# Scans on the unscaled input, both through the token product, and later constants, in an eight-core audio tower

## The chip, the cores and the metric

The kernel runs on the 8 cores of one Trainium2 chip, one sample of the batch on each core, with the same program on every core and nothing exchanged between them. The metric is the time of the slowest core in device microseconds.

## The reference

x is (8, 128, 750): sample, channel, token. What is computed for each sample:

```python
# tokens
fwd = ewma(x over tokens)            # carry = 0.1*x + 0.9*carry, the first value is x itself
bwd = ewma(x over tokens, reversed)  # and reversed back
h = ((fwd + bwd) * 0.5) @ W.T + b    # 750 x 256
# layer 0
h = h + attention(layernorm(h))      # 16 heads of 16, causal, softmax, @ Wo
h = h + experts(layernorm(h))        # top-1 of 8: its own norm, scale and bias, 64 hidden, gelu, W2 + b2
# layer 1
h = h + attention_rotary(layernorm(h))
h = h + int8_product(layernorm(h))   # rows and rhs rounded to int8, product scaled back
```

## The kernel before

The 750 tokens are six blocks of 125 rows, taken in three parts of two blocks (`blocks_of(p)`). The work is cut into steps, such as ("tok", p), ("stats", n, p), ("xt", n, p), ("qk", layer, w, p), ("max", layer, round, unit) or ("b2",). `all_steps` (from line 165) says what each step needs. `program` plans them on a model of the engines with the costs of `WORK` (lines 122 to 138) and the earliest times of `FROM` (line 145): whenever an engine is free it takes the ready step with the longest way behind it. The outcome is a written order for each engine, `ORDER`, which the engine walks from first to last. Engines process their instructions in order, so a step that waits for a load holds up all that stands behind it on its engine. The times of the plan are not those of the chip; only its order is used.

The head goes like this. SyncE issues twelve loads (L579) on one queue: x, first (the token weights and an identity), b_tok, w_qvk, causal, misc (constants, among them the bias b_2 of the experts), and then w_o0, w1, w2, rhs, w_qkv and w_o1. GpSimd (POOL) fills constants (L960 to L976), the largest the rows of ones of `kp[1]` (L973). VectorE (DVE) does the step "scan": it multiplies x by 0.05 (L1026), two end columns by 0.5 (L1027), runs the forward and the backward scan (L1030, L1031), copies the end columns (L1033, L1034) and adds both scans in three parts (L1037), each of which lets TensorE (PE) go on with ("tok", p) (L637): two blocks of 125 tokens by the 256 columns of w_tok, one matmul each, which the profile records as two. Products go through a ring of two PSUM buffers, so the third token product waits until the first is used.

Next on DVE is "b2" (L1044 to L1056): it waits for misc and splits b_2 into three bf16 parts, which the experts' second product (`w2`) uses far behind. Then come the token sums (L1065, res = product + b_tok), the statistics of the first normalisation (L1076, L1080), POOL's reciprocal root (`root`, L994 to L999), ScalarE's (ACT) normalisation (L865), PE's transposes (L620), ACT's copy (L858), PE's products with w_qvk (L653), and a split of each result into three bf16 parts by ACT and DVE (L858, L1093, L1104). SyncE writes each part to HBM ("out", L584), waits for that and reads it back as strips of heads ("strips", L593, twelve transfers for a part of the tokens). The search for row maxima (`max_`, PE L693, DVE L1120 and L1123) needs the strips. The row shifts go through the same queue (L598). POOL's step "prepare" waits for causal and misc and casts two constants (L980, L982). The rest of the kernel is attention, experts, attention again and the int8 product, mixed by the plan.

Of the kernel before, what the change touches and what calls it, by code (L numbers as in the profile page):

```python
# [18 lines left out]
F32 = mybir.dt.float32  # L19
BF16 = mybir.dt.bfloat16  # L20
ALU = mybir.AluOpType
ACT = mybir.ActivationFunctionType
AX = mybir.AxisListType

CORES, C_IN, T = 8, 128, 750
D, H, DH = 256, 16, 16
E, HID = 8, 64
TB = 125
NT = T // TB
NP = 3  # L30
BP = NT // NP
# [4 lines left out]
ALPHA = 0.1  # L36
# [78 lines left out]
def max_work(layer, r, u):  # L115
# [4 lines left out]


WORK = {
    "scan": [("DVE", 4.3)], "prepare": [("POOL", 2.5)], "b2": [("DVE", 3.6)],
    "bias1": [("PE", 0.4), ("DVE", 0.1), ("POOL", 2.0)],
    "rhs": [("DVE", 4.8)], "rhsturn": [("PE", 0.3), ("ACT", 0.5)], "rhsscale": [("PE", 0.3), ("ACT", 0.3)],
    "tok": [("PE", 1.0), ("DVE", 0.6)], "stats": [("DVE", 0.95), ("POOL", 1.35)], "apply": [("ACT", 1.0)],
    "xt": [("PE", 0.5), ("ACT", 0.5)],
    "qk": lambda layer, w, p: [("PE", (1.85, 0.5)[layer]), ("ACT", 0.5), ("DVE", 0.6)],
    "mid": [("ACT", 0.55)], "low": [("DVE", 0.6)], "out": [("SP", 0.47)],
# [12 lines left out]
FIRST = {"shift": 100, ("scores", 0): 20, ("stats", 4): 30, ("values", 1): 10, ("max", 0): 10, "w1": -10,  # L142
         "stats": 20, "store": 5, "low": 20, ("turn", 0): 20, ("v", 0): -10}

FROM = {"scan": 3.7, "prepare": 9.0, "b2": 9.0, "bias1": 30.0, "rhs": 140.0, "w2": 30.0}


def blocks_of(p):
    return range(BP * p, BP * (p + 1))
# [94 lines left out]
def program():  # L244
# [46 lines left out]
    def ready(s, i):  # L291

        at = [FROM.get(s[0], 0.0)]
        if before[s] is not None:
# [66 lines left out]
def tower(nc, x, first, b_tok_in, wqvk_in, causal_in, misc_in, wo0_in, w1_in, w2_in, wqkv_in, wo1_in, rhs_in, out):  # L361
    ctx = ExitStack()
    with ctx:
        def sb(name, shape, dt=F32):
            return ctx.enter_context(nc.sbuf_tensor(name, shape, dt))

        def sem(name):
            return ctx.enter_context(nc.semaphore(name))
# [6 lines left out]
        w_tok, identf = w_first[:, 0:D], w_first[:, D:D + 128]  # L375
        b_tok = sb("b_tok", [TB, D])
# [39 lines left out]
        res = sb("res", [TB, NT, D])  # L416
        stats = sb("stats", [TB, NT, 6])
# [8 lines left out]
        parts = [[sb(f"parts{w}_{i}", [128, 3, KC, TP], BF16) for i in range(2)] for w in range(2)]  # L426
# [20 lines left out]
        fwd, bwd = (hidden[:, i * T:(i + 1) * T] for i in range(2))  # L447
        b_2r = hidden[:, 2 * T:2 * T + D]
        b_2c = hidden[:, 2 * T + D:2 * T + D + D // 2].bitcast(BF16)

        xin, xs = (parts[w][0][:].rearrange("p q c t -> p (q c t)").bitcast(F32) for w in range(2))
        ends = sb("ends", [128, 2])
        lgm = sb("lgm", [TB, 2, NT])
        sel = sb("sel", [TB, NT, E])
        mk = sb("mk", [TB, NT, 128], BF16)
# [16 lines left out]
        s_b2 = sem("b2_split")  # L472
        s_scaled = sem("w1_scaled")
        s_zeroed = sem("sums_zeroed")
        s_xs = sem("x_scaled")
        s_scan = sem("scanned")
        s_ewma = sem("ewma_ready")
        s_stats = [sem(f"norm{n}_stats") for n in range(5)]
        s_mv = [sem(f"norm{n}_moments") for n in range(5)]
        s_veps = [sem(f"norm{n}_veps") for n in range(5)]  # L480
# [26 lines left out]
        def need(eng, semaphore, n):  # L507

            if n > 0:
                eng.wait_ge(semaphore, n)  # L510

        def reads(steps):

            at = {}
            for s in steps:
                i, n = PLACES[s]
                at[i] = max(at.get(i, 0), n + 1)
            return at
# [6 lines left out]
        def take(eng, s, *results):  # L525

            i, n = PLACES[s]
            at = reads(results)
            at[i] = max(at.get(i, 0), n)
            for j, k in at.items():  # L530
                need(eng, done[j], k)
            return bank[i]

        def filled(ins, s):
            ins.then_inc(full[PLACES[s][0]], 1)

        def await_full(eng, s):
            i, n = PLACES[s]
            eng.wait_ge(full[i], n + 1)
            return bank[i]  # L540

        def consumed(ins, s):
            ins.then_inc(done[PLACES[s][0]], 1)
# [9 lines left out]
        def tokens(p):  # L553
            return slice(p * TP, (p + 1) * TP)
# [57 lines left out]
        def _(pe):  # L612
            mm = nc.tensor.matmul
# [15 lines left out]
                filled(last, s)  # L629

            def tok(s, p):
                o = take(pe, s)
                if p == 0:
                    pe.wait_ge(s_load["first"], 16)
                pe.wait_ge(s_ewma, p + 1)
                for j, t in enumerate(blocks_of(p)):
                    last = mm(o[0:TB, j * D:(j + 1) * D], fwd[:, t * TB:(t + 1) * TB], w_tok, start=True, stop=True)  # L637
                filled(last, s)

            def xt_(s, n, p):  # L640
# [194 lines left out]
            def ffn(s, p):  # L835
                o = take(pe, s, ("qt", p), *[("rhsturn",)] * (p == 0))
                for j in range(BP):
# [3 lines left out]
                filled(last, s)  # L841

            walk("PE", {"tok": tok, "xt": xt_, "qk": qk, "v": v, "bias1": bias1, "max": max_, "shift": shift, "scores": scores,
                  "values": values, "turn": turn, "ao": ao_, "wo": wo, "logit": logit, "mask": mask, "w1": w1, "w2": w2,
                  "qktok": qktok, "rhsturn": rhsturn, "rhsscale": rhsscale, "qt": qt, "ffn": ffn})
# [170 lines left out]
        def _(dve):  # L1016
            v = nc.vector
# [4 lines left out]
            def scan(s):  # L1022

                dve.wait_ge(s_load["x"], 16)
                dve.wait_ge(s_const, 1)
                v.tensor_scalar(xs, xin, ALPHA * 0.5, None, ALU.mult)  # L1026
                v.tensor_scalar(ends[:], xin[:, 0::T - 1], 0.5, None, ALU.mult).then_inc(s_xs, 1)  # L1027
                dve.wait_ge(s_xs, 1)
                factor = decay[:].broadcast_to([128, T - 1])
                v.tensor_tensor_scan(fwd[:, 1:T], factor, xs[:, 1:T], ends[:, 0:1], ALU.mult, ALU.add)  # L1030
                v.tensor_tensor_scan(bwd[:, 0:T - 1][:, ::-1], factor, xs[:, 0:T - 1][:, ::-1],  # L1031
                                     ends[:, 1:2], ALU.mult, ALU.add)
                v.tensor_copy(fwd[:, 0:1], ends[:, 0:1])  # L1033
                v.tensor_copy(bwd[:, T - 1:T], ends[:, 1:2]).then_inc(s_scan, 1)  # L1034
                dve.wait_ge(s_scan, 1)
                for p in range(NP):
                    v.tensor_tensor(fwd[:, tokens(p)], fwd[:, tokens(p)], bwd[:, tokens(p)], ALU.add).then_inc(s_ewma, 1)  # L1037

            def b2(s):

# [17 lines left out]
            def part(buffer, p):  # L1058
                return buffer[:, BP * p:BP * (p + 1), :]

            def tok(s, p):
                o = await_full(dve, s)
                if p == 0:
                    dve.wait_ge(s_load["b_tok"], 16)
                consumed(v.tensor_tensor(part(res, p), o[0:TB, :].rearrange("p (t d) -> p t d", t=BP),  # L1065
                                         b_tok[:].unsqueeze(1).broadcast_to([TB, BP, D]), ALU.add), s)

            def stats_(s, n, p):

# [181 lines left out]
            def store(s, p):  # L1251
                await_done(dve, ("ffn", p))
                v.tensor_tensor(part(res, p), part(res, p), part(xh, p), ALU.add).then_inc(s_out, 1)

            load()
            walk("DVE", {"scan": scan, "b2": b2, "tok": tok, "stats": stats_,
                  "wo": lambda s, layer, t: add_to_res(s, t), "w2": add_to_res, "qk": qk, "low": low, "bias1": bias1,
                  "max": max_, "turn": turn, "logit": gate, "qktok": qktok, "rhs": rhs, "quant": quant, "ffn": ffn,
# [72 lines left out]
```

## Time and profile before

| what | us |
|---|---|
| median of 3 runs | 352.52 |
| lowest and highest | 350.73, 353.45 |
| span of the profiled execution, slowest core (7) | 349.1 |
| spans of the other cores | 340.7 to 349.0 |
| busy on core 7: PE, DVE, ACT, POOL | 263.7, 208.6, 170.4, 61.5 |

The profiled execution's own device time is not among the times shown; its span is, and the median of the runs stands 3.4 us above it. The profile is of one execution with all cores. Times in it count from the first instruction. "PE L637 MATMUL x8" in a timeline is eight records in a row; the number ahead of the engine is the time they cover together, and the bracket says how long the engine had been idle and what ended that.

### The profile page before, as it was taken

Reading aid. Unit: us, or ns where it says so; the run is one execution under the profiler, and the core shown is the slowest. Engines: PE = TensorE matmul, PEld = TensorE weight load, DVE = VectorE, ACT = ScalarE, POOL = GpSimd, SP = SyncE. Lnnn points to the kernel's source line nnn. Section 1 sums busy time; section 2 is a strip of 40 time slices with the busy share of each in tenths; the row PEclk is TensorE's granted clock in tenths of the full one; section 3 lists DMA queues with packets and bytes.
Section 4 is the critical chain, followed back from the end, with each engine's and each line's share of the span. In section 5 each row is a group of like instructions: output and inputs, shape, how many; then the busy total and the mean of one; then the engine's idle time right before and its main releaser. Section 6 shows DMA issues by size and latency. Waiting matters only on the chain. (4 is left out here: it accounts for less than half of the span.)

```text
span 349.1 us, 5930 instructions; the slowest of 8 cores (340.7 to 349.1 us)
## 1 busy us (share of the span) xinstructions
PE 263.7 (76%) x2146; PEld 185.8 (53%) x2146; DVE 208.6 (60%) x640; ACT 170.4 (49%) x318; POOL 61.5 (18%) x132
## 2 busy tenths in 40 slices
PE   0406855737999999999988689499957999897721
PEld 0204745626666687674654668475635666463401
DVE  5444342735787795777166455458943989991041
ACT  9404440004585778663871252264652666674310
POOL 8014000202322321120021100122210130211010
PEclk9965996956999999999999689659996999996865
DMA  7950298986000000000068139300490000002000
GB/s 141 241 188 5 91 143 166 205 119 76 4 2 3 3 2 2 2 4 1 0 114 133 21 104 129 36 2 0 130 135 7 3 0 3 4 0 61 1 0 29
DMA packets 15208, 20.13 MB, mean 58 GB/s; under 512 B 2147, under 2 KB 12366, under 8 KB 15179
## 3 DMA queue, kind: packets, MB, share of 16 engines
q1 hardware_dynamic: 15179, 19.75, 30.5%
q8 instruction: 17, 0.28, 0.4%
q14 instruction: 12, 0.10, 0.1%
HBM read 14.23 MB, written 5.38 MB: 56 GB/s over the span
## 5 line engine op out<-in xcount | busy, mean ns | idle before, releaser
L909 ACT ACTIVATE probs<-st 125x500 f32<-125x500 f32 x168 | 91.9, 586 | 53.0 <-PE st L721 50.5
L1120 DVE CUSTOM_DVE_ANT_0 aside<-bank,causal 125x500 bf16<-125x500 f32 (+1 forms) x128 | 75.1, 608 | 24.3 <-PE bank L693 23.2
L693 PE MATMUL bank<-kp,qp 96*125 96x250 bf16 (+1 forms) x384 | 71.9, 286 | 22.7 <-DMA kp<-spread 22.3
L721 PE MATMUL st<-qp,kp 99*125 99x250 bf16 (+1 forms) x384 | 66.6, 282 | 11.7 <-DMA qp<-mt 8.6
L693 PEld LDWEIGHTS bank<-kp,qp 96*125 96x125 bf16 x384 | 50.3, 155 | 37.7 <-DMA kp<-spread 23.9
L1123 DVE TENSOR_REDUCE mx<-bank 125x1 f32<-125x250 f32 (+2 forms) x88 | 41.6, 483 | 30.8 <-PE bank L697 17.8
L1008 POOL TENSOR_SCALAR_AFFINE_SELECT probs<-probs 125x500 f32<-125x500 f32 x48 | 30.9, 646 | 153.9 <-ACT probs L909 153.6
L721 PEld LDWEIGHTS st<-qp,kp 99*125 99x125 bf16 x384 | 42.1, 147 | 28.6 <-ACT probs L909 11.0
L739 PE MATMUL acc<-probs,va 125*17 125x250 f32 (+1 forms) x768 | 53.4, 371 | 2.1 <-ACT probs L909 1.3
L865 ACT ACTIVATE xn<-res,offset,rstd 125x256 f32<-125x256 f32 x24 | 13.0, 592 | 25.7 <-POOL offset L999 25.5
L739 PEld LDWEIGHTS acc<-probs,va 125*17 125x17 f32 x768 | 15.2, 98 | 19.0 <-issue 10.2
L637 PE MATMUL bank<-w_first,hidden 128*125 128x256 f32 x12 | 5.8, 655 | 22.1 <-DVE hidden L1037 12.5
L858 ACT ACTIVATE os<-acc 128x250 f32<-128x250 f32 x24 | 9.1, 380 | 20.4 <-PE acc L739 20.4
L1093 DVE TENSOR_TENSOR rest<-bank,parts 128x500 f32<-128x500 f32 x12 | 8.0, 675 | 18.4 <-ACT parts L858 17.6
L858 ACT ACTIVATE va<-bank 125x256 f32<-125x256 f32 x12 | 4.6, 384 | 28.2 <-PE bank L628 28.2
L858 ACT ACTIVATE xt<-bank 128x500 f32<-128x500 f32 (+1 forms) x21 | 12.4, 588 | 9.0 <-PE bank L620 5.3
L637 PEld LDWEIGHTS bank<-w_first,hidden 128*125 128x125 f32 x12 | 3.7, 325 | 23.5 <-issue 12.5
L994 POOL TENSOR_SCALAR veps<-mv 125x2 f32<-125x2 f32 x15 | 3.4, 223 | 71.6 <-DVE mv L1080 71.3
L1085 DVE TENSOR_TENSOR res<-bank,res 125x256 f32<-125x256 f32 x18 | 7.6, 422 | 12.6 <-PE bank L628 7.2
L628 PE MATMUL bank<-w_o,xt 128*125 128x256 f32 x48 | 14.1, 426 | 1.3 <-ACT xt L858 0.7
L653 PE MATMUL bank<-xt,w_qvk 128*128 128x250 f32 x48 | 12.7, 425 | 1.9 <-DVE rest L1093 1.9
L858 ACT ACTIVATE parts<-bank 128x500 bf16<-128x500 f32 x12 | 7.0, 584 | 13.2 <-PE bank L661 8.0
(128 smaller groups left out, 366.0 us busy)
## 6 DMA issues: line engine op xcount, KB each, us to landing
spread<-parts SPq DMA_DIRECT2D x12, 375.0 KB, 3.6
qp<-spread SPq DMA_DIRECT2D x36, 125.0 KB, 4.5
kp<-spread SPq DMA_DIRECT2D x36, 125.0 KB, 6.7
w<-in_w SPq DMA_DIRECT2D x2, 512.0 KB, 14.8
w_qvk<-in_wqvk SPq DMA_DIRECT2D x1, 768.0 KB, 13.5
w_qkv<-in_wqkv SPq DMA_DIRECT2D x1, 768.0 KB, 16.5
out<-res SPq DMA_DIRECT2D x3, 250.0 KB
w_o<-in_wo SPq DMA_DIRECT2D x2, 256.0 KB, 15.8
```

Of the source, the lines that this page charges most:

```text
L628: last = mm(o[0:TB, 0:D], xt[:, c, t * TB:(t + 1) * TB], weights[:, c], start=(c == 0), stop=(c == KC - 1))
L637: last = mm(o[0:TB, j * D:(j + 1) * D], fwd[:, t * TB:(t + 1) * TB], w_tok, start=True, stop=True)
L653: last = mm(o[:, c * TP:(c + 1) * TP], w_qvk[:, k, col:col + 128], xt[:, k, tokens(p)], start=(k == 0), stop=(k == KC - 1))
L693: last = mm(o[0:TB, j * n + k:j * n + k + w], qp[0:KROWS, p, h0 + j, i % BP * TB:(i % BP + 1) * TB], kp[layer][0:KROWS, (k0 + k) // TP, h0 ...
L721: last = mm(st[n % SBANKS][0:TB, j * nq:(j + 1) * nq], kp[layer][:, kb // BP, h, kb % BP * TB:(kb % BP + 1) * TB], qp[:, p, h, TP - nq:TP] ...
L739: last = mm(acc[32 * j:32 * j + DH + 1, a % ABANKS, TP - nq:TP], va[layer][:, kb, g * GH + j, :], probs[:, n % RING, j * nq:(j + 1) * nq], ...
L858: return nc.scalar.activation(o, i, ACT.Copy)
L865: last = nc.scalar.activation(dst[:, t, :], src[:, t, :], ACT.Identity, bias=offset[:, t:t + 1], scale=rstd[:, t:t + 1])
L909: nc.scalar.activation(probs[:, chunk % RING, half * 500:(half + 1) * 500], st[n % SBANKS][0:TB, 0:500], ACT.Exp, scale=scale).then_inc(s_ ...
L1008: g.affine_select(out=o, in_=o, compare_op=ALU.is_ge, fill=0.0, base=0, pattern=[[0, GH], [1, TB]], channel_multiplier=-1).then_inc(s_mask ...
L1120: ins = v.tensor_tensor_reduce(masked[:, (layer * NUNITS + FIRST_UNIT[r] + u) % ASIDE, 0:n], o[0:TB, 0:n], causal[:, T - n:T], 1.0, NEG, A ...
L1123: ins = v.tensor_reduce(to, o[0:TB, 0:nh * n].rearrange("p (h t) -> p h t", h=nh), AX.X, ALU.max)
```

## The change

The scans run on x itself: the ends are x/0.1 in place of 0.5 x, and what was the factor 0.05 on x is now a factor of 0.05 in the token sum. The scans are not added any more: PE multiplies both with w_tok and sums them in PSUM, and the first product waits for each scan's own semaphore. The planner's costs of scan, prepare, b2 and tok are others. The earliest time of "b2" is 45 in place of 9, and that of "prepare" 24 in place of 9. The earliest time of "scan" is 4.7 in place of 3.7.

```diff
 WORK = {
-    "scan": [("DVE", 4.3)], "prepare": [("POOL", 2.5)], "b2": [("DVE", 3.6)],
+    "scan": [("DVE", 4.0)], "prepare": [("POOL", 1.5)], "b2": [("DVE", 3.2)],
...
-    "tok": [("PE", 1.0), ("DVE", 0.6)], "stats": [("DVE", 0.95), ("POOL", 1.35)], "apply": [("ACT", 1.0)],
+    "tok": [("PE", 2.5), ("DVE", 0.6)], "stats": [("DVE", 0.95), ("POOL", 1.35)], "apply": [("ACT", 1.0)],
...
-FROM = {"scan": 3.7, "prepare": 9.0, "b2": 9.0, "bias1": 30.0, "rhs": 140.0, "w2": 30.0}
+FROM = {"scan": 4.7, "prepare": 24.0, "b2": 45.0, "bias1": 30.0, "rhs": 140.0, "w2": 30.0}
...
-                pe.wait_ge(s_ewma, p + 1)
-                for j, t in enumerate(blocks_of(p)):
-                    last = mm(o[0:TB, j * D:(j + 1) * D], fwd[:, t * TB:(t + 1) * TB], w_tok, start=True, stop=True)
+                for n, way in enumerate((fwd, bwd)):
+                    if p == 0:
+                        pe.wait_ge(s_scan, n + 1)
+                    for j, t in enumerate(blocks_of(p)):
+                        last = mm(o[0:TB, j * D:(j + 1) * D], way[:, t * TB:(t + 1) * TB], w_tok,
+                                  start=(n == 0 and j == 0), stop=(n == 1), skip_group_check=True)
                 filled(last, s)
...
-                v.tensor_scalar(xs, xin, ALPHA * 0.5, None, ALU.mult)
-                v.tensor_scalar(ends[:], xin[:, 0::T - 1], 0.5, None, ALU.mult).then_inc(s_xs, 1)
-                dve.wait_ge(s_xs, 1)
+                v.tensor_scalar(fwd[:, 0:1], xin[:, 0:1], 1.0 / ALPHA, None, ALU.mult)
+                v.tensor_scalar(bwd[:, T - 1:T], xin[:, T - 1:T], 1.0 / ALPHA, None, ALU.mult).then_inc(s_ends, 1)
+                dve.wait_ge(s_ends, 1)
                 factor = decay[:].broadcast_to([128, T - 1])
-                v.tensor_tensor_scan(fwd[:, 1:T], factor, xs[:, 1:T], ends[:, 0:1], ALU.mult, ALU.add)
-                v.tensor_tensor_scan(bwd[:, 0:T - 1][:, ::-1], factor, xs[:, 0:T - 1][:, ::-1],
-                                     ends[:, 1:2], ALU.mult, ALU.add)
-                v.tensor_copy(fwd[:, 0:1], ends[:, 0:1])
-                v.tensor_copy(bwd[:, T - 1:T], ends[:, 1:2]).then_inc(s_scan, 1)
-                dve.wait_ge(s_scan, 1)
-                for p in range(NP):
-                    v.tensor_tensor(fwd[:, tokens(p)], fwd[:, tokens(p)], bwd[:, tokens(p)], ALU.add).then_inc(s_ewma, 1)
+                v.tensor_tensor_scan(fwd[:, 1:T], factor, xin[:, 1:T], fwd[:, 0:1], ALU.mult, ALU.add).then_inc(s_scan, 1)
+                v.tensor_tensor_scan(bwd[:, 0:T - 1][:, ::-1], factor, xin[:, 0:T - 1][:, ::-1],
+                                     bwd[:, T - 1:T], ALU.mult, ALU.add).then_inc(s_scan, 1)
...
-                consumed(v.tensor_tensor(part(res, p), o[0:TB, :].rearrange("p (t d) -> p t d", t=BP),
-                                         b_tok[:].unsqueeze(1).broadcast_to([TB, BP, D]), ALU.add), s)
+                consumed(v.scalar_tensor_tensor(out=part(res, p), in0=o[0:TB, :].rearrange("p (t d) -> p t d", t=BP),
+                                                scalar=ALPHA * 0.5, in1=b_tok[:].unsqueeze(1).broadcast_to([TB, BP, D]),
+                                                op0=ALU.mult, op1=ALU.add), s)
```

## Rows read from the trace of the kernel before

**Rows 1.** The page: DMA share in 40 slices of 8.7 us.
```profile
DMA  7950298986000000000068139300490000002000
```
**Rows 2.** Spans and granted clock of three cores.
```profile
core 4: 347.6 us, clock 0.889
...
core 6: 340.7 us, clock 0.906
core 7: 349.1 us, clock 0.870
```
**Rows 3.** Timeline of core 7, 0 to 12 us (start, duration, engine, line).
```profile
2.64 5.10 POOL L973 MEMSET kp<- 3x6000 f32 x1
...
4.67 3.48 DVE L1026 TENSOR_SCALAR parts<-parts 128x750 f32<-128x750 f32 x1 [3.21 <-DMA parts<-in_x]
...
7.88 0.41 POOL L976 CAST identb<-w_first 128x128 bf16<-128x128 f32 x1
8.06 0.24 DVE L1027 TENSOR_SCALAR ends<-parts 128x2 f32<-128x2 f32 x1
8.34 1.78 DVE L1030 TENSOR_TENSOR_SCAN hidden<-decay,ends,parts 128x749 f32<-128x749 f32 x1
...
10.04 1.75 DVE L1031 TENSOR_TENSOR_SCAN hidden<-decay,ends,parts 128x749 f32<-128x749 f32 x1
...
11.91 0.63 SPq L579 DMA_DIRECT2D w_o<-in_wo  x1
11.93 1.08 DVE L1037 TENSOR_TENSOR hidden<-hidden 128x250 f32<-128x250 f32 x3
```
**Rows 4.** Timeline of core 7, 12 to 40 us.
```profile
12.50 3.71 PE L637 MATMUL bank<-w_first,hidden 128*125 128x256 f32 x8 [12.50 <-DVE hidden L1037]
...
21.85 0.28 DVE L1044 CAST b_2s<-misc 8x256 bf16<-8x256 f32 x1 [8.83 <-DMA misc<-in_misc]
...
25.07 1.29 DVE L1065 TENSOR_TENSOR res<-bank,b_tok 125x512 f32<-125x512 f32 x2
...
26.27 0.74 DVE L1076 BATCH_NORM_STATS2 stats<-res 125x6 f32<-125x256 f32 x2
...
29.01 1.09 ACT L865 ACTIVATE xn<-res,offset,rstd 125x256 f32<-125x256 f32 x2 [16.73 <-POOL offset L999]
...
30.16 1.09 PE L620 MATMUL bank<-w_first,xn 125*128 125x125 f32 x4 [2.27 <-ACT xn L865]
...
32.70 5.44 PE L653 MATMUL bank<-xt,w_qvk 128*128 128x250 f32 x16
...
36.28 0.59 ACT L858 ACTIVATE parts<-bank 128x500 bf16<-128x500 f32 x1 [2.41 <-PE bank L653]
```
**Rows 5.** Timeline of core 4: its first piece out.
```profile
34.37 2.28 SPq L584 DMA_DIRECT2D spread<-parts  x2
```
**Rows 6.** Timeline of core 6: its first piece out.
```profile
34.30 2.28 SPq L584 DMA_DIRECT2D spread<-parts  x2
```
**Rows 7.** DMA issues of core 7 (count, KB, us from issue to landing).
```profile
w_qvk<-in_wqvk SPq DMA_DIRECT2D x1, 768.0 KB, 13.5
...
w_o<-in_wo SPq DMA_DIRECT2D x2, 256.0 KB, 15.8
```
**Rows 8.** Windows of 1 us of core 7: PE busy (instructions), granted clock, DMA share, GB/s.
```profile
36.00:37.00 1.00, 1.00 (x5) 0.74 0.00 0
```
**Rows 9.** Timeline of core 7, 38 to 83 us.
```profile
39.05 2.28 SPq L584 DMA_DIRECT2D spread<-parts  x2
...
39.66 3.64 PE L653 MATMUL bank<-xt,w_qvk 128*128 128x250 f32 x16 [1.10 <-DVE rest L1093]
...
41.97 2.72 SPq L593 DMA_DIRECT2D qp<-spread  x6
...
57.88 2.67 SPq L593 DMA_DIRECT2D qp<-spread  x6
...
82.10 0.55 DVE L1120 CUSTOM_DVE_ANT_0 aside<-bank,causal 125x375 bf16<-125x375 f32 x1 [8.31 <-PE bank L693]
```

More of the change, by code:

```diff
@@ L449, in tower @@
         b_2c = hidden[:, 2 * T + D:2 * T + D + D // 2].bitcast(BF16)
-        xin, xs = (parts[w][0][:].rearrange("p q c t -> p (q c t)").bitcast(F32) for w in range(2))
-        ends = sb("ends", [128, 2])
+        xin = parts[0][0][:].rearrange("p q c t -> p (q c t)").bitcast(F32)
         lgm = sb("lgm", [TB, 2, NT])
@@ L474, in tower @@
         s_zeroed = sem("sums_zeroed")
-        s_xs = sem("x_scaled")
+        s_ends = sem("ends_set")
         s_scan = sem("scanned")
-        s_ewma = sem("ewma_ready")
         s_stats = [sem(f"norm{n}_stats") for n in range(5)]
```

## The prediction, made before the change was run

> **What bounds the kernel now.** I read the core list first, then the timeline of the slowest core from its start, then the DMA share and the issues of the queue, and last the place where VectorE (DVE) next stands idle. Core 7 is the slowest, 349.1 us; the others lie within 8.4 us of it, core 6 lowest [rows 2]. The median of the runs shown is 352.5 us, so 3.4 us lie around the profiled span; I carry those unchanged and make every sum against 349.1. A measurement of this kernel tells about 1% (3.5 us) from no change.
>
> The head of the kernel is a chain with a hole in it. x has landed by 4.67, yet DVE's scaling of it takes 3.48 us [rows 3]. In the same stretch GpSimd (POOL) sets 6000 elements from 2.64 to 7.74, and the scaling ends 0.4 us after that. The two scans of about 1.75 us follow, then the adds, and TensorE (PE) starts the token product at 12.50 and has two thirds of it by 16.21 [rows 4]. Its results lie there until 25.07. What DVE waits for is the load of misc: its next instruction, the first of the bias split (L1044), starts at 21.85 after 8.83 us idle, and the split takes until 25.07, 3.2 us. So 8.8 us of the head are a wait in an in-order queue for a load which that token sum doesn't need.
>
> From 25.07 the chain is regular: two sums of tokens, statistics at 26.27, normalised at 29.01, transposed from 30.16, products with w_qvk from 32.70 at half clock, first piece done by ScalarE (ACT) at 36.28, and SyncE's first piece out to HBM at 39.05 [rows 9]. From there to about 82 the core's queue is the limit: the page shows the DMA engines nearly full (digits 9, 8, 9, 8 and 6 in the slices from 44 to 87) [rows 1], and SyncE can send the first strips at 41.97 and the next ones only at 57.88, when the queue has let the next piece through [rows 9]. After that PE has work without a pause of note.
>
> Does a start won in the head reach the end? Three cores answer. Core 7 sends its first piece at 39.05, core 4 at 34.37, core 6 at 34.30 [rows 5, 6, 9]. Span minus that time is 310.0, 313.2 and 306.4 us, mean 309.9. So the early cores are earlier by 4.7 us at the first piece and by 1.5 and 8.4 at the end (mean 5.0): the head counts about one for one, with some 3 us of scatter per core behind it.
>
> **The change, part by part.**
> Scaling removed. The 750-element operation and the two-element one go; two operations on one element each come. If they are free of the POOL fill, the scans start near 5.0; if they are held as the scaling was, they end just after 7.74. The nearest row is the two-element operation: it took 0.24 us and ended at 8.30, and POOL's cast ended at 8.29 [rows 3], as if it too was held by POOL. I take held: scans from 8.34 as before (gain 0; bounds 0 and 3.3 us).
>
> The Trainium skill (SBUF — State Buffer, Who interferes with whom) says that a DVE tensor_scalar in a two-port mode and a GpSimd operation exclude each other for a whole instruction, whichever is first, while a scan with two SBUF inputs is only in the way of GpSimd reads. By it the one-element operations wait for the fill and the scans would not have had to; for 750 elements the trace agrees (3.48 us), for one element no row here shows it. Its result is the "held" case; without it the sum is the second rival's.
>
> Copies and adds removed. Two copies and the first of three adds (from the second scan's end at 11.79 to about 12.35; three adds take 1.08 from 11.93) [rows 3] leave the way to PE. In their place PE waits for the first scan alone and starts when that is done: 8.34 + 1.78 + 0.15 (the gap between the add's end and PE, 12.35 to 12.50) = 10.27.
>
> Token product doubled. 12 PE records become 24. Eight records took 3.71 us (0.44 each) in 12.50 to 16.21 [rows 4]; now the first eight are part 0, four on the forward scan from 10.27 to 12.03 and four on the backward scan, which ended at 11.79 and so is ready at 11.95: part 0 is complete at 10.27 + 3.71 = 13.98, where it was complete near 14.3 before (four records). The other 16 records lie beside the normalisation of part 0 if PE's clock has risen by then. In this trace the granted clock rose from half (1.2 GHz) to full (2.4) at about 36.5 [rows 8], 3.8 us after PE became busy without gaps at 32.70. The same from 10.27 gives 14.1. At full clock 16 product records take 3.64 us [rows 9], so parts 1 and 2 end near 18, before the transpose of part 0 is ready. At half clock they end at 13.98 + 7.1 = 21.1. I take the first; bounds 0 and 2.5 us.
>
> The sum of tokens. It is now a scalar_tensor_tensor over the same elements; two of the old ones took 1.29 us [rows 4]. I take the same 0.66; only part 0's is on the path, so at worst +0.66, and nothing makes it shorter.
>
> The wait removed. DVE comes to part 0's sum at 14.03 with no wait for misc ahead of it: ends 14.69. Then as before [rows 4]: statistics' start to ACT's start 2.74 (26.27 to 29.01), ACT's start to the transpose 1.15: 14.72 + 2.74 + 1.15 = 18.6 (30.16 before; 11.5 us earlier). The transposes at full clock (0.6), ACT's copy (0.6), eight records of the first w_qvk product at full clock (1.8; 3.58 before) bring ACT's first piece to 21.7, and from there 2.77 us (36.28 to 39.05) to the piece out: 24.5. The next lateness is the order: if PE does part 1's transpose ahead of that product, as now, part 1's normalisation ends near 20.8 and the piece goes at 26.0. I take the middle, 25.3.
>
> What then comes last. w_qvk is loaded 13.5 us after its issue, near 15.7 [rows 7], under 19.8, so no wait. The queue itself is later: the last load is issued at 11.91 [rows 3] and such loads take 15.8 us [rows 7], near 27.7, and pieces stand behind it. A piece landed 2.9 us after its issue (39.05 to 41.97); behind the loads it lands near 29.3 in place of 28.2. I charge 1.0 us of that on the cores with late loads: effective first piece 26.3 on core 7, 25.3 where loads are earlier; mean 25.8.
>
> The bias split moved. Eight instructions of DVE, 3.2 us, no DMA, are planned at 45 or later, which in the real time is among the maxima of the second round, near 70. DVE has 8.31 us idle ahead of 82.10, while PE waits for the strips [rows 9]. That hides it: 0. Without that cover it delays one round of maxima by at most 3.2. Whatever stands behind it on DVE (maxima, and through their buffers PE's next search products) has the same cover. POOL's two casts (1.0 us) go behind the three normalisations; nobody needs them before the first maxima at 56: 0, or 1.0 if one gets in front of a normalisation.
>
> **The sum.** First piece out at an effective 25.8, plus 309.9, is 335.7 for a middling core. The slowest of eight lies above it by the scatter: in these three cores up to 3.3. That gives 339.0. Since earliness arrives perhaps not wholly (the early cores' 4.7 became 1.5 in one of two) I add 0.5: 339.5, or 9.6 us less than 349.1. 352.5 - 9.6 = 342.9 us. Note that cores 4 and 6 gain only 9 us in the head, core 7 about 13: the late landing of misc made the difference between cores, and it goes. Own range of this case 340 to 345.5.
>
> **The rivals.**
> 1. PE is the new bound of the head: the clock stays at half through the token product, the last 16 records hold up the transpose of part 0 to 21.1, and the w_qvk product runs at half clock too (+1.8). First piece near 29.5, 3.7 us later than forecast: 346.5. For it: all eight records from 12.50 to 16.21 ran 0.44 apart, twice the step at full clock [rows 4, 9]. Against: 24 records in a row are a longer stretch than any ahead of 32. Chance 0.13.
> 2. The one-element operations are not held. Scans at 5.0, first piece near 22, but behind the loads on core 7: some 1 us gained there and 3.3 on the others: 340.5. Against it the two-element row. Chance 0.12.
> 3. The head is hidden anyway: the pieces of all eight cores now go out at once, partly with the loads, and the transfers take back what the head gave. For it: DMA at its limit from 45 to 82. Against: core 4's and core 7's strips keep nearly one pace though they start 5 us apart. With two thirds given back: 349.5. It also covers the change not doing what it says. Chance 0.10.
> 4. Slower. The order of all five engines comes from the plan, whose costs and times change (tokens 1.0 to 2.5, the split at 45), so the order behind the head may change too. One place for it: the split lands between two maxima in the stretch where PE has no idle time, PE's search products wait for their buffer, and each following round of maxima and its row of shifts is late in turn. One such stop is 3.2 us; the head's 9.6 is used up from the third, and five such stops (16 us against 9.6 won) give 359. The split exists once, so this needs the order to go wrong beyond it. Chance 0.03.
>
> **How the numbers follow.** Forecast 0.62; rivals 0.13, 0.12, 0.10 and 0.03. The range from 338.5 (rival 2 with its scatter) to 348 (rival 1 with half of what the order may add) leaves out rivals 3 and 4 and a little of each side, under 2 in 10. Faster by over 1% (under 349.0) holds for the forecast, rivals 1 and 2 and a sliver of 3: 0.88. Within 1%: 0.09. Slower: 0.03.
>
> **What would show it.** Right: DVE's first token sum near 14.0, with no misc wait ahead of it; the first transpose near 18.6; the first piece out near 25 on all cores within about 1.5 us of each other; the split in a pause near 60 to 70, and DVE's wait of some 5 us left behind it. A first scan at 5 is rival 2; a transpose that waits for PE's own records, or a granted clock of 0.5 at 16 to 20, is rival 1; a first piece at 25 with the second strips later than 45 is rival 3; a later stage (from the third strips to the end) longer than the 310 less some 40 us it has now is rival 4. The forecast is wrong as a whole if span minus first piece isn't near 310.

## The result: the head came 13 us earlier, and the end not at all

The changed kernel takes 354.7 us (median of 20 runs) against 352.2 us for the kernel before on the same chips. The ratio is 1.0072, interval 1.004 to 1.0104: slower by a little under 1%. The forecast was 342.9 us, with a range that ended at 348.0. Some executions are slower, with the granted clock of some cores down to 0.80; the ratios leave the slow ones out and the medians don't, so the two need not agree.

In the profiled execution core 1 is the slowest, and the other cores lie much as before. The list of cores of the changed kernel:

```profile
core 0: 343.0 us, clock 0.877
core 1: 350.7 us, clock 0.875
...
core 5: 349.7 us, clock 0.875
```

The head did what the change says. Timeline of the changed kernel, core 1, from its start (start, duration, engine, line, in brackets the idle time before and what ended it), against [rows 3, 4]:

```profile
2.64 5.10 POOL L975 MEMSET kp<- 3x6000 f32 x1
4.50 0.15 DVE L1028 TENSOR_SCALAR hidden<-parts 128x1 f32<-128x1 f32 x1 [3.04 <-DMA parts<-in_x]
...
4.75 1.78 DVE L1032 TENSOR_TENSOR_SCAN hidden<-decay,hidden,parts 128x749 f32<-128x749 f32 x1
...
6.67 5.54 PE L638 MATMUL bank<-w_first,hidden 128*125 128x256 f32 x16 [6.67 <-DVE hidden L1032]
...
11.73 0.69 DVE L1062 SCALAR_TENSOR_TENSOR res<-bank,b_tok 125x512 f32<-125x512 f32 x1 [3.54 <-DMA b_tok<-in_b_tok]
...
12.48 1.99 PE L638 MATMUL bank<-w_first,hidden 128*125 128x256 f32 x8 [0.27 <-DVE res L1062]
...
16.35 0.65 PE L618 MATMUL bank<-w_first,xn 125*128 125x125 f32 x4 [1.88 <-ACT xn L867]
...
17.72 5.06 PE L655 MATMUL bank<-xt,w_qvk 128*128 128x250 f32 x16 [0.72 <-issue]
...
23.95 2.28 SPq L582 DMA_DIRECT2D spread<-parts  x2
```

The scans start at 4.75, not 8.34; the token sum at 11.73, not 25.07, with no wait for misc ahead of it; the transpose at 16.35, not 30.16; the first piece goes out at 23.95 where core 7 of the kernel before has 39.05 [rows 9]. Span minus first piece is 350.7 - 23.95 = 326.8 us, where the three cores of before had 306 to 313. As the mean of all eight cores it is 324.1 us, and was 309.8.

So the time came back behind the head. The page shows in which waits. Three groups of the kernel before: ScalarE's exponentials (L909), TensorE's search for maxima (L693) and its scores (L721). The numbers are busy us and mean ns, then the idle time ahead of the group and the part of it that the named releaser ended:

```profile
L909 ACT ACTIVATE probs<-st 125x500 f32<-125x500 f32 x168 | 91.9, 586 | 53.0 <-PE st L721 50.5
...
L693 PE MATMUL bank<-kp,qp 96*125 96x250 bf16 (+1 forms) x384 | 71.9, 286 | 22.7 <-DMA kp<-spread 22.3
L721 PE MATMUL st<-qp,kp 99*125 99x250 bf16 (+1 forms) x384 | 66.6, 282 | 11.7 <-DMA qp<-mt 8.6
```

The page of the changed kernel, the same three and its DMA share (40 slices of 8.8 us, for [rows 1]):

```profile
DMA  7967989850000000000176177002930010000000
...
L911 ACT ACTIVATE probs<-st 125x500 f32<-125x500 f32 x168 | 91.8, 586 | 60.3 <-PE st L723 58.1
L695 PE MATMUL bank<-kp,qp 96*125 96x250 bf16 (+1 forms) x384 | 71.1, 285 | 32.6 <-DMA kp<-spread 29.9
...
L723 PE MATMUL st<-qp,kp 99*125 99x250 bf16 (+1 forms) x384 | 66.0, 283 | 15.3 <-DMA qp<-mt 12.4
```

Nobody works longer: busy time and mean of each group are the same within 0.8 us. TensorE waits 7.6 us more for strips and 3.8 us more for the rows of shifts. The DMA row has lost the pause that the kernel before has from 26 to 44 us (its digits 0 and 2).

To find the places I took, from each trace, the start of SyncE's steps and averaged it over the eight cores. Each entry is that mean minus the mean of the kernel before, in us:

| kernel | first piece out | last strips of layer 0 begin, (0,0,2) | shift (0,0) | shift (0,1) | shift (1,2) | last store |
|---|---|---|---|---|---|---|
| before, start itself | 36.7 | 69.9 | 72.8 | 90.7 | 255.4 | 342.0 |
| changed | -13.4 | -11.7 | -8.0 | -6.0 | +4.8 | +0.9 |
| e2_rhs141 | -14.1 | -11.8 | -8.4 | -6.1 | -6.7 | -6.6 |
| e3_swap | -14.1 | -11.5 | -10.8 | -11.0 | -0.6 | -4.6 |
| e6_rhs141_swap | -14.0 | -12.3 | -11.4 | -12.5 | -11.9 | -11.3 |
| e4_before_new_order | -1.1 | -0.3 | +2.8 | +4.9 | +15.5 | +10.8 |
| e7_swap_pe | -14.0 | -11.7 | -11.0 | -11.8 | -9.1 | -7.8 |
| e9_rhs141_shift_first | -13.7 | -9.9 | -13.8 | -16.6 | -17.1 | -17.9 |
| e1_old_order | -10.7 | -8.7 | -8.1 | -8.8 | -9.7 | -9.1 |
| e5_b2_only | -7.1 | -4.4 | -4.6 | -4.9 | -6.1 | -6.9 |
| e8_scan_only | -0.5 | +0.2 | +0.5 | 0.0 | -0.5 | 0.0 |
| e10_before_shift_first | -0.1 | +2.9 | -0.9 | -3.8 | -3.6 | -3.9 |

The row "changed" has two falls: between the last strips of layer 0 and shift (0,1), 5.7 us, and between there and shift (1,2), 10.8 us, of which 3.9 come back by the last store. Both are steps that stand in another order than before.

**The first place: a row behind twelve strips.** TensorE's scores of a round wait for the row of its shift, one transfer. The kernel before issues the row of shift (0,0) between the six strips (0,0,2) and the six strips (0,1,2); the plan of the changed kernel puts it behind both. Timeline of the kernel before, core 7:

```profile
71.22 0.26 ACT L858 ACTIVATE mt<-bank 96x125 bf16<-96x125 bf16 x1
71.23 2.67 SPq L593 DMA_DIRECT2D qp<-spread  x6
...
73.95 0.89 SPq L598 DMA_DIRECT2D qp<-mt  x1
74.89 3.14 SPq L593 DMA_DIRECT2D kp<-spread  x6
...
80.66 1.09 PE L721 MATMUL st<-qp,kp 99*125 99x250 bf16 x4 [7.64 <-DMA qp<-mt]
```

And of the changed kernel, core 1, the same stretch:

```profile
61.44 0.28 DVE L1041 CAST b_2s<-misc 8x256 bf16<-8x256 f32 x1
...
61.94 3.25 SPq L591 DMA_DIRECT2D qp<-spread  x6
...
62.90 0.26 ACT L860 ACTIVATE mt<-bank 96x125 bf16<-96x125 bf16 x1
...
63.90 0.41 DVE L1053 TENSOR_TENSOR b_2s<-hidden 8x256 bf16<-8x256 f32 x1
...
65.23 2.79 SPq L591 DMA_DIRECT2D kp<-spread  x6
...
68.07 0.89 SPq L596 DMA_DIRECT2D qp<-mt  x1
...
77.40 1.09 PE L723 MATMUL st<-qp,kp 99*125 99x250 bf16 x4 [11.39 <-DMA qp<-mt]
78.84 0.55 DVE L1118 CUSTOM_DVE_ANT_0 aside<-bank,causal 125x375 bf16<-125x375 f32 x1 [12.06 <-PE bank L695]
```

ScalarE has the row ready at 63.16. SyncE gets to it 4.9 us later, and TensorE can use it only 9.3 us after that (77.40), having stood for 11.39 us. The transfer is behind twelve strips in the queue. The Trainium skill (DMA: Bandwidth & Descriptors, Queues, rings and completion order) says that each DMA engine takes a ring's descriptors in their order; e9 below agrees, where the row ahead of the strips was used 4.0 us after its issue. In these rows one also reads that the bias split (L1041 to L1053, 61.44 to 64.31) is hidden: VectorE still has 12.06 us of idle time behind it.

**The second place: one date in the plan.** The order is the planner's, and the planner is part of the kernel, so both orders can be read by evaluating it. The step "rhs" (DVE, 4.8 in the plan's units) may not start before 140. These are the plan's own times, which are not the chip's; DVE's steps around that date, first in the plan of before, then in the changed one:

```
before   139.37 w2(3)   139.92 stats(3,1)   140.87 rhs
changed  140.00 rhs     144.80 w2(3)        145.75 stats(3,1)
```

In the changed plan all that comes in front has shifted, DVE happens to be free at 140.00 with only "rhs" ready, and w2(3) and stats(3,1), with which part 1 goes from layer 0 into layer 1, come behind its 4.8. The plan then fills the gap with the end of part 0. 268 of TensorE's 596 steps stand at another place than in the plan of before, 244 of them at another than with "rhs" from 141 on. With 141 the changed plan has the order of before on every engine from the end of the first round of maxima on, but for shift (0,0) and the bias split. What it costs on the chip can be seen at TensorE's wait for the last strips of layer 1. Timeline of the changed kernel, core 1:

```profile
247.02 3.54 SPq L591 DMA_DIRECT2D kp<-spread  x6
...
258.22 0.78 PE L695 MATMUL bank<-kp,qp 96*125 96x250 bf16 x3 [6.51 <-DMA kp<-spread]
...
263.68 0.72 SPq L596 DMA_DIRECT2D qp<-mt  x1
```

And of e2_rhs141, core 1, where only that date is changed:

```profile
247.82 2.80 SPq L591 DMA_DIRECT2D kp<-spread  x6
252.14 0.73 SPq L596 DMA_DIRECT2D qp<-mt  x1
...
258.83 0.78 PE L695 MATMUL bank<-kp,qp 96*125 96x250 bf16 x3 [5.58 <-DMA kp<-spread]
```

Both wait until 258 for the strips (258.22 and 258.83). But e2 has the row of shift (1,2) out at 252.14, so that it travels while TensorE waits. In the changed kernel TensorE's part of shift (1,2) stands behind the waiting maxima, and the row goes at 263.68, 11.5 us later.

### The profile page after: what moved, and what is told of

It is laid out like the page before. It is cut to its first block and busy times, and to the rows that moved or that the text cites. A ratio compares the mean times of both kernels' runs of the same rounds, so it can differ in the third digit from the quotient of the medians.

```text
span 350.7 us, 5946 instructions; the slowest of 8 cores (343.0 to 350.7 us)
## 1 busy us (share of the span) xinstructions
PE 266.4 (76%) x2158; PEld 185.2 (53%) x2158; DVE 203.3 (58%) x635; ACT 170.8 (49%) x318; POOL 62.3 (18%) x132
## 5 line engine op out<-in xcount | busy, mean ns | idle before, releaser
L695 PE MATMUL bank<-kp,qp 96*125 96x250 bf16 (+1 forms) x384 | 71.1, 285 | 32.6 <-DMA kp<-spread 29.9
L695 PEld LDWEIGHTS bank<-kp,qp 96*125 96x125 bf16 x384 | 48.8, 152 | 47.6 <-DMA kp<-spread 31.8
L723 PEld LDWEIGHTS st<-qp,kp 99*125 99x125 bf16 x384 | 41.9, 147 | 34.0 <-DMA qp<-mt 13.8
L860 ACT ACTIVATE xt<-bank 128x500 f32<-128x500 f32 (+1 forms) x21 | 12.4, 589 | 16.0 <-PE bank L618 12.5
L626 PE MATMUL bank<-w_o,xt 128*125 128x256 f32 x48 | 15.1, 448 | 0.9 <-ACT xt L860 0.7
L1153 DVE RECIPROCAL rden<-bank 125x16 f32<-125x16 f32 x12 | 3.1, 256 | 20.9 <-PE bank L752 20.7
L655 PE MATMUL bank<-xt,w_qvk 128*128 128x250 f32 x48 | 12.3, 414 | 3.5 <-DVE rest L1091 2.7
L638 PE MATMUL bank<-w_first,hidden 128*125 128x256 f32 x24 | 7.5, 477 | 6.9 <-DVE hidden L1032 6.7
L655 PEld LDWEIGHTS bank<-xt,w_qvk 128*128 128x128 f32 x48 | 9.9, 212 | 5.3 <-ACT xt L860 3.1
## 6 DMA issues: line engine op xcount, KB each, us to landing
w_qkv<-in_wqkv SPq DMA_DIRECT2D x1, 768.0 KB, 16.9
```

Source lines behind the costliest of these rows:

```text
L626: last = mm(o[0:TB, 0:D], xt[:, c, t * TB:(t + 1) * TB], weights[:, c], start=(c == 0), stop=(c == KC - 1))
L655: last = mm(o[:, c * TP:(c + 1) * TP], w_qvk[:, k, col:col + 128], xt[:, k, tokens(p)], start=(k == 0), stop=(k == KC - 1))
L695: last = mm(o[0:TB, j * n + k:j * n + k + w], qp[0:KROWS, p, h0 + j, i % BP * TB:(i % BP + 1) * TB], kp[layer][0:KROWS, (k0 + k) // TP, h0 ...
L723: last = mm(st[n % SBANKS][0:TB, j * nq:(j + 1) * nq], kp[layer][:, kb // BP, h, kb % BP * TB:(kb % BP + 1) * TB], qp[:, p, h, TP - nq:TP] ...
L860: return nc.scalar.activation(o, i, ACT.Copy)
```

## The experiments

All ratios are to the kernel before, run beside each in five rounds. The theory: the order behind the head took back the gain, in two places. Its rivals: the new instructions themselves cost something later (the split in front of maxima, the token sum with a factor), or the transfers take the head's gain back whatever the order.

**e2_rhs141**: the changed kernel with the date moved by one unit.

```diff
-FROM = {..., "rhs": 140.0, "w2": 30.0}
+FROM = {..., "rhs": 141.0, "w2": 30.0}
```

> The changed kernel with one number of the plan altered: the earliest time of the step rhs is 141 in place of 140. With it the written order of every engine is that of the kernel before from the first maxima on, but for SyncE's shift (0,0), which still stands behind the last strips. Theory order (the late order of layer 1 gives back about 6 us, the shift behind the strips 6 more): 6 us under before, 346, ratio 0.983; the fourth stage of transfers and layer 1 at one lead of 6 us throughout. Theory transfers (what the head wins is lost in the queue whatever the order): as the changed kernel, ratio 1.005 to 1.01.

Measured: 346.4 us, ratio 0.988 (0.9832 to 0.9927). One number in a table of dates is worth 1.9% of the changed kernel. In the table of starts the second fall is gone, the first is not.

**e3_swap**: the changed kernel, one SyncE step moved after the planning.

```diff
+def later(order, step, behind):
+    order.remove(step)
+    order.insert(order.index(behind) + 1, step)
 STEPS = all_steps()
 ORDER = program()
+later(ORDER["SP"], ("strips", 0, 1, 2), ("shift", 0, 0))
```

> The changed kernel, with only SyncE's order altered: the row of shifts (0,0) is sent ahead of the last strips of layer 0, as in the kernel before. Theory order: the lead at shift (0,1) is 9 to 12 us in place of 6, and the late order still costs its 6: 349, ratio 0.99 (0.985 to 1.0). If the strips themselves and not the shift's place bound that stage, the lead at shift (0,1) stays 6 us and the ratio 1.007.

Measured: 348.3 us, ratio 0.9922 (0.9888 to 0.9956). Here the first fall is gone and the second is not.

**e6_rhs141_swap**: both edits.

> Both: the plan's rhs at 141 and SyncE's shift ahead of the last strips, so behind the head nothing but the split of the bias differs from before. Theory order: the whole lead of the head of 12 us arrives, 340 to 342, ratio 0.966 to 0.972. Theory transfers: 1.0 or above.

Measured: 341.7 us, ratio 0.9742 (0.9694 to 0.979), 9.8 us under its kernel before. That is a little less than expected: of 14.0 us at the first piece 11.3 reach the last store. The two places add: 1.9% and 1.5% apart, 3.3% together (1.0072 to 0.9742).

**e4_before_new_order**: the other way round, the kernel before with the changed kernel's plan (`WORK` and `FROM`), but "b2" and "prepare" put back in front.

```diff
+ORDER["DVE"].remove(("b2",))
+ORDER["DVE"].insert(1, ("b2",))
+ORDER["POOL"].remove(("prepare",))
+ORDER["POOL"].insert(0, ("prepare",))
```

> The kernel before with the changed kernel's written orders, but the split of the bias and GpSimd's casts where they were. Its head has no gain. Theory order: slower than before by what the orders cost, 10 to 14 us: 364, ratio 1.03 to 1.04. Theory transfers: the order is neutral, ratio 0.995 to 1.005.

Measured: 363.6 us, ratio 1.0373 (1.0337 to 1.0409), 13 us slower. The new order alone, with none of the changed instructions, costs about what separates the changed kernel from e6: +10.8 us at the last store here, and 0.9 + 11.3 = 12.2 there.

**e7_swap_pe**: e3_swap, and TensorE takes two maxima of layer 1 behind shift (1,2).

```diff
+later(ORDER["SP"], ("strips", 0, 1, 2), ("shift", 0, 0))
+later(ORDER["PE"], ("max", 1, 3, 0), ("shift", 1, 2))
+later(ORDER["PE"], ("max", 1, 3, 1), ("max", 1, 3, 0))
```

> The changed kernel with two orders mended by hand: SyncE issues shift (0,0) ahead of the strips (0,1,2), as in e3_swap, and TensorE takes the maxima (1,3,0) and (1,3,1) behind shift (1,2) instead of ahead of it. Everything else of the late order of the changed kernel stays. Theory A (the late order costs its 6 us because TensorE stands at the maxima (1,3,0), which wait for the last strips of layer 1, with shift (1,2) queued behind): most of what was left in e3_swap comes back, ratio 0.975 to 0.985, shift (1,2) starts on SyncE 5 to 6 us earlier than in e3_swap. Theory B (the late order costs by its other part, the end of part 0 taken early): no change against e3_swap, ratio 0.99 to 0.995.

Measured: 348.8 us beside 352.9, ratio of the runs compared 0.9783 (0.9722 to 0.9844). Shift (1,2) starts 8.5 us earlier than in e3, more than expected, but at the last store only 3.2 of e3's missing 6.7 us are back. So the wait of TensorE at those maxima is about half of the late order's cost; by the ratio it may be more, and the interval doesn't tell. The rest lies in the other steps that the date moves, since e7 and e6 differ in nothing else. I suspect those of part 0 that the new order takes early, but no run tries them apart, and that is not shown.

**e1_old_order**: the changed instructions with the full old order, head included (old `WORK` and `FROM`).

```diff
+later(ORDER["DVE"], ("b2",), ("max", 0, 1, 1))
+later(ORDER["POOL"], ("prepare",), ("stats", 0, 2))
```

> The changed code (scans on the unscaled input, token product in PSUM, bias split and casts moved) with the full order of the kernel before on every engine, the head's steps included, the split behind max (0,1,1) and the casts behind stats (0,2) as the change has them. Theory A (order alone took the gain back): the head's 12 us arrive in full, ratio 0.972 to 0.980, within 1.5 us of e6_rhs141_swap, since the order is the same but for the head. Theory B (the new scans, their sum in PSUM or the split itself cost something later): ratio 0.985 or more.

Measured: 343.0 us, ratio 0.9688 (0.9635 to 0.974). No cost of the changed instructions later on shows (theory B had 0.985 or more); with the old order they win 3%. The expectation that the whole of the 12 us arrives was too high for the starts: 10.7 us at the first piece and 9.1 at the last store, so the new head order is worth some 3 us at the first piece. By the ratios e1 and e6 overlap.

**e5_b2_only**: the kernel before, with the same two moves as e1 and nothing else.

> The kernel before, in its own order, with only the split of the second expert bias moved behind max (0,1,1) and GpSimd's casts behind stats (0,2); the scans stay on the scaled input. Theory A (the wait for the bias is the part of the head that costs, and the scans' place is nearly free): the token sum starts about 14.3 us instead of 25.1, the first piece goes out some 10 us earlier than before, ratio 0.970 to 0.982. Theory B (half of the gain is the scan's): the first piece goes out 5 to 6 us earlier, ratio 0.983 to 0.988.

Measured: 352.7 us beside 352.9, ratio of the runs compared 0.9879 (0.9809 to 0.9949). Theory A saw the token sum rightly and the rest not: the first piece is 7.1 us earlier in the table, between the 10 of theory A and the 5 to 6 of theory B, and the ratio is at the end of theory B's range. Timeline of e5, core 6:

```profile
14.58 0.69 DVE L1072 TENSOR_TENSOR res<-bank,b_tok 125x512 f32<-125x512 f32 x1 [1.57 <-PE bank L644]
16.29 0.69 DVE L1072 TENSOR_TENSOR res<-bank,b_tok 125x512 f32<-125x512 f32 x1 [1.01 <-PE bank L644]
...
29.68 2.79 SPq L591 DMA_DIRECT2D spread<-parts  x2
```

The sum starts at 14.58, 10.5 us ahead of [rows 4], and the first piece goes at 29.68, 9.4 us ahead of core 7's 39.05 [rows 9]; the 1.1 us between the two are the second sum, which now waits 1.01 us for TensorE. The rest of the miss was my choice of core: core 7 got misc late, and the mean first piece of the kernel before is at 36.7, 2.35 us under core 7's. 9.4 - 2.35 = 7.05 us, and the table shows 7.1. Of these 7.1 us, 6.9 arrive at the last store. The ratio itself says less, 4.3 us, with an interval of 5 us.

**e8_scan_only**: the changed instructions, the old order, and "b2" and "prepare" in front as before.

> The changed kernel's scans and its token product summed in PSUM, but every engine in the order of the kernel before, the bias sum in front of the token sum on VectorE and GpSimd's casts in front as well, so that both still wait for the load of the table with the bias (21.85 us in the kernel before). Theory A (the scan's place is worth something only once the token sum no longer waits for the bias): the token sum starts at about 25 us as before, although TensorE has its part 6 us earlier; the first piece goes out within 1 us of the kernel before, ratio 0.995 to 1.003. Theory B (the earlier product of TensorE also shortens what follows the token sum, since the second product is then done ahead of it): the first piece goes out 1 to 3 us earlier, ratio 0.989 to 0.995.

Measured: 353.6 us, ratio 1.0004 (0.9968 to 1.0041): no difference. Timeline of e8, core 1:

```profile
6.83 6.52 PE L638 MATMUL bank<-w_first,hidden 128*125 128x256 f32 x16 [6.83 <-DVE hidden L1032]
...
22.29 0.28 DVE L1041 CAST b_2s<-misc 8x256 bf16<-8x256 f32 x1 [13.93 <-DMA misc<-in_misc]
...
25.51 1.29 DVE L1062 SCALAR_TENSOR_TENSOR res<-bank,b_tok 125x512 f32<-125x512 f32 x2
```

TensorE starts 5.7 us earlier, and VectorE waits 13.93 us for misc in place of 8.83. The two parts of the change are not two sums: the scans are worth nothing while the wait stands, and 3.6 us at the first piece (7.1 to 10.7) once it is gone.

**e9_rhs141_shift_first**: e6, but SyncE takes shift (0,0) ahead of both strips. It is the fastest kernel of the study.

```diff
-FROM = {..., "rhs": 140.0, "w2": 30.0}
+FROM = {..., "rhs": 141.0, "w2": 30.0}
...
+later(ORDER["SP"], ("strips", 0, 0, 2), ("shift", 0, 0))
+later(ORDER["SP"], ("strips", 0, 1, 2), ("strips", 0, 0, 2))
```

> e6_rhs141_swap with SyncE's shift (0,0) ahead of both strips (0,0,2) and (0,1,2). Theory A (the shift row lands late because its transfer stands behind the strips issued just ahead of it): the row issued ahead of both lands sooner, TensorE's wait of 5.9 us ahead of its product goes below 3 us, and the time is 1 to 4 us below e6_rhs141_swap, ratio 0.962 to 0.972. Theory B (the strips are what the next product wants, and ScalarE's row is ready only about 1 us after SyncE would have issued them): the strips start 1 us later and the time stays within 1 us of e6_rhs141_swap or above it, ratio 0.972 to 0.978.

Measured: 336.8 us, ratio 0.9511 (0.9458 to 0.9565). Theory A's wait is right, and the gain is larger than it said: 6.6 us below e6 at the last store, where it had 1 to 4. Timeline of e6, core 1:

```profile
58.30 4.07 SPq L597 DMA_DIRECT2D qp<-spread  x6
59.44 0.27 ACT L866 ACTIVATE mt<-bank 96x125 bf16<-96x125 bf16 x1
...
62.42 0.89 SPq L602 DMA_DIRECT2D qp<-mt  x1
...
68.67 1.09 PE L729 MATMUL st<-qp,kp 99*125 99x250 bf16 x4 [5.90 <-DMA qp<-mt]
```

And of e9, core 1:

```profile
57.38 0.27 ACT L867 ACTIVATE mt<-bank 96x125 bf16<-96x125 bf16 x1
57.67 0.89 SPq L603 DMA_DIRECT2D qp<-mt  x1
...
58.60 2.84 SPq L598 DMA_DIRECT2D qp<-spread  x6
...
61.62 1.09 PE L730 MATMUL st<-qp,kp 99*125 99x250 bf16 x4 [1.33 <-DMA qp<-mt]
```

The row is on its way 0.02 us after ScalarE has it, and TensorE's wait falls from 5.90 to 1.33 us. The strips (0,0,2) start 2.4 us later than in e6 and the strips (0,1,2) 0.5 us; everything that SyncE sends from shift (0,1) on is earlier.

**e10_before_shift_first**: the same two moves in the kernel before.

> The kernel before, with one step moved: SyncE issues the row of shift (0,0) ahead of both strips (0,0,2) and (0,1,2), where the kernel before has it between them. Theory A (what e9_rhs141_shift_first won over e6_rhs141_swap was the row's wait behind twelve strips, which the kernel before has too, with 7.64 us of TensorE ahead of its product): 4 to 5 us here as well, ratio 0.984 to 0.990, the wait for the row below 3 us. Theory B (it won because with the shorter head the strips come at another moment): less than 1.5 us, ratio above 0.995.

Measured: 349.4 us, ratio 0.9893 (0.9852 to 0.9934). The ratio lies at the upper end of theory A's range. At shift (0,1) it gives 3.8 us, near the 4.1 us there between e6 and e9; at the last store 3.9, where e9 is 6.6 us ahead of e6. What the other 2.5 us of e9 are, which arise in layer 1, I can't say. TensorE's wait for the row, core 7, is 2.37 us where it was 7.64:

```profile
70.11 0.26 ACT L865 ACTIVATE mt<-bank 96x125 bf16<-96x125 bf16 x1
...
70.40 0.89 SPq L605 DMA_DIRECT2D qp<-mt  x1
...
74.27 1.09 PE L728 MATMUL st<-qp,kp 99*125 99x250 bf16 x4 [2.37 <-DMA qp<-mt]
```

So the place of one row in SyncE's queue is a change of its own, about as large as the scans' part, and most of what it gives doesn't hang on the shorter head.

## Why the prediction was wrong, point by point

- **Scaling removed, taken as held by POOL's fill (scans from 8.34).** Wrong, and rival 2's condition held: the one-element operation took 0.15 us at 4.50, in the middle of POOL's fill of 2.64 to 7.74. The two-element row on which I took "held" ends with POOL's cast, but it was the wrong row to carry over. Worth 3.6 us at the scans. I had also read the Trainium skill too coarsely: by its page VectorE: DVE Perf Modes (Mode 2×_2P — use both read ports for one tensor) that mode splits the outermost dimension of more than one element in two halves, one for each port. An operation on one element has no such dimension, so by this rule it would stay out of the shared ports; the trace agrees (0.15 us at 4.50), and the 750 elements that were held (3.48 us) [rows 3] have one.
- **Token product.** PE began 0.14 us behind the first scan, as worked out. The last eight records took 1.99 us, where eight took 3.71 in the kernel before [rows 4], so I read that the clock had risen before the last part. It did not stay up: TensorE then had nothing for 1.88 us ahead of the transpose, and the windows of the changed kernel, core 1, show the granted clock at its lower level in the product with w_qvk (busy us and count of PE, PEld, DVE, ACT, POOL, then the clock, DMA share and GB/s):

```profile
18.00:19.00 1.00, 1.00 (x3) 0.84 (x3) 0.00 (x0) 0.60 (x2) 0.40 (x2) 0.50 1.04 264
...
21.00:22.00 1.00, 1.00 (x7) 0.89 (x6) 0.18 (x1) 0.87 (x2) 0.47 (x1) 1.00 0.36 141
```

  Its 16 records took 5.06 us, against 3.64 for the same product later on [rows 9]. The forecast had the clock rise once and stay.
- **The sum of tokens.** 0.69 us in place of 0.66: as taken.
- **The wait removed.** Right: misc no longer holds the sum. What I hadn't priced is that the sum then meets the next load: b_tok. On cores 1, 3, 5 and 6 it is the last to come. So the difference between cores, which was to go with misc, stays: first pieces go out from 21.2 to 27.3, where about 1.5 us apart was forecast. Timeline of the changed kernel, core 3:

```profile
14.38 0.69 DVE L1062 SCALAR_TENSOR_TENSOR res<-bank,b_tok 125x512 f32<-125x512 f32 x1 [6.66 <-DMA b_tok<-in_b_tok]
```

- **First piece out.** Forecast 25.3 (an effective 25.8), measured 23.3 as the mean of eight cores: 13.4 us earlier than before. The head was mis-sized by 2 us, in the kernel's favour.
- **The bias split moved, cost 0.** Right: it lies in VectorE's pause and leaves 12.06 us of it. POOL's casts (20.4 to 22.1) are behind the normalisations and cost nothing.
- **"Plus 309.9": the head counts one for one.** This is the step that failed: 326.8 on core 1, 16.9 us more, and 324.1 as the mean of eight cores, 14.2 more. What the runs showed in its place is the new order, which costs 10.8 us at the last store on its own (e4). As a statement on a kept order it was sound: e6 has 14.0 at the first piece and 11.3 at the last store, and its 9.8 us under the kernel before is close to the 9.6 of the forecast. That closeness is luck: a head 2 us too late and an arrival 2 us too full offset each other. But the three cores I compared all run the same order, so they can show what a late start does and not what a new plan does.
- **Rival 4, slower, 0.03.** Its premise was the cause: the costs and dates feed the plan, and so the order behind the head may change. Its mechanism was not: the split does not land between maxima where it hurts. The chance was set as if an accident were needed several times over; one moved step and one crossed date were enough, some 5 us and some 7 us (e3, e2). The table of costs and the planner stand in the kernel, and both orders could have been evaluated before the forecast was made.
- **Rivals 1 and 3.** The lower clock (rival 1) shows in the w_qvk product, 1.4 us, and didn't hold up the transpose. Rival 3, the transfers take it back, falls with e6: with the order kept most of the head arrives, in the same busy stretch of the queue.

## What to carry to other kernels

Where an order is planned, a changed cost or date is a change to every step behind it: compare both orders, step by step and engine by engine, before pricing anything, and take a fixed date in the plan as an edge that the slightest shift can cross. Measure the order apart from the instructions, by giving each code the other's order; here +3.7% and -3.1% hid behind a measured +0.7%. And where all transfers go through one queue, try the small one that an engine waits for ahead of the large ones that are wanted later: here it paid 3.9 us at the last store (e10) and 6.6 (e9 against e6), though the strips (0,0,2) then start 2.9 and 2.4 us later.

## What the runs showed of the hardware that I had not expected

- VectorE's 750-element scaling beside POOL's fill ends at a fixed moment, not after a fixed time. Timeline of e5_b2_only, core 0:

```profile
2.64 5.10 POOL L980 MEMSET kp<- 3x6000 f32 x1
3.88 4.27 DVE L1033 TENSOR_SCALAR parts<-parts 128x750 f32<-128x750 f32 x1 [2.42 <-DMA parts<-in_x]
```

  On core 0 it takes 4.27 us from 3.88 and ends at 8.15; on core 7 of [rows 3] 3.48 us from 4.67, also 8.15: the fill's end at 7.74 and 0.41 more. It is so on all eight cores of the four kernels that keep this scaling (before, e4, e5, e10), with starts from 3.72 to 5.60. The scan isn't held by the same fill: 1.78 us at 4.75, the same as at 8.34 [rows 3].
- The row of shift (0,0), 96 x 125 bf16, issued behind twelve strips was used by TensorE 9.3 us after its issue (68.07 to 77.40); ahead of them, in e9, 4.0 us after it (57.67 to 61.62).
- The landing of the small load b_tok differs widely between cores with the same program: no wait on core 7 (token sum at 10.88), 6.66 us of wait on core 3.
